# A cross-attention block on eight cores: contiguous input loads, more warming matmuls, and three moves on TensorE

### What does this kernel compute?

```python
x = x + xattn(layernorm(x), ctx, ctx, Wq, bq, Wk, bk, Wv, bv, Wo, bo)     # 16 heads of 16; x [8, 64, 256], ctx [8, 1601, 256]
x = x + attn(layernorm(x), ...)   # global layer with latent keys and values, then local layer; both causal, 64 tokens
x = x + ffn(layernorm(x), ...)    # 8 experts, top 1, times the router's weight

def xattn(q, k, v, ...):
    qh, kh, vh = split(q @ Wq + bq), split(k @ Wk + bk), split(v @ Wv + bv)
    scores = einsum('bhsd,bhtd->bhst', qh, kh) / sqrt(16)
    out = einsum('bhst,bhtd->bhsd', softmax(scores), vh)
    return merge(out) @ Wo + bo
# inside attn's global layer: latent = x @ kv_down; k = latent @ k_up; v = latent @ v_up
```

### What does the change do?

- Every weight is laid out by the host so that each partition's data is one run in memory, and one for each chunk of the context; `raw` holds the chunks one behind the other. `wkv` becomes `wk` and `wv`.
- x (twice, for both halves of the partitions) and the output bias come in the table of constants: x in its first part, the bias in its second. The separate loads of x and bias go; the down and up matrices come in one load. The late loads have another order.
- 16 warming matmuls in place of 13 at the start, and 3 more behind the transposes of x.
- ScalarE splits chunk 1 of the context right after the queries, ahead of the second key result of chunk 0.
- The row maxima and the identity that spreads them are fp32r.
- The product of the down and up matrices (UP) goes from before the spreading of the maxima to behind S step 7, into other banks.
- The first output projection goes from behind the third-last S step to behind the last one, and of the 6 filling matmuls there 1 is left.

```diff
-C_FIRST = C_BK + DC
+C_X = C_BK + DC
+C_FIRST = C_X + D
...
-    order += V(11, 12) + [("UP",), ("MB", 0)]
+    order += V(11, 12) + [("MB", 0)]
 
     late = [[("MH", n, f)] for n in (2, 3) for f in range(2)] + [[("MB", 1)]]
     for s in range(len(STEPS)):
-        order += [("S", s)] + (late[s] if s < len(late) else [])
+        order += [("S", s)] + (late[s] if s < len(late) else [("UP",)] if s == NP else [])
...
-        wkv = sb("wkv", [P, DC, 2 * D])
+        wk, wv = (sb(n, [P, DC, D]) for n in ("wk", "wv"))
...
-        raw = sb("raw", [P, DC, T])
+        bq_col, bk_col, bv_col = const[:, C_BQ:C_BK], const[:, C_BK:C_X], const[:, C_BV:C_NORM]
+        raw = sb("raw", [P, DC * T])
...
-        maxima, row_max = sb("maxima", [P, DC, PAIRS, NCH]), sb("row_max", [P, DC, PAIRS])
+        maxima, row_max = sb("maxima", [P, DC, PAIRS, NCH]), sb("row_max", [P, DC, PAIRS], F32R)
+        ident_r = sb("ident_r", [P, P], F32R)
...
-        mb_bank, s_bank, o_ps, out_ps, comb_ps = bank[0:2], banks[:, 2:8], bank[0:2], bank[6], bank[1]
+        mb_bank, s_bank, o_ps, out_ps, comb_ps = bank[0:2], banks[:, 2:8], bank[0:2], bank[6], bank[6:8]
...
+        def raw_part(n):
+            at = slice(DC * EDGES[n], DC * EDGES[n] + DC * width(n, real=True))
+            return at, raw[:, at].rearrange("p (c t) -> p c t", c=DC)
...
-            by_rows = "(c p) n -> p c n"
-
             def load_context(n):
-                c = cols(n, real=True)
-                sp.dma_start(raw[:, :, c], io["ctx_t"][:, c].rearrange("(c p) t -> p c t", p=P)).then_inc(ctx_loaded[n], 16)
-
-            sp.dma_start(x_in[0:NQ, :], io["x"]).then_inc(x_loaded, 16)
+                at = raw_part(n)[0]
+                sp.dma_start(raw[:, at], io["ctx_t"][:, at]).then_inc(ctx_loaded[n], 16)
+
             sp.dma_start(const[:, 0:C_FIRST], io["table"][:, 0:C_FIRST]).then_inc(first_loaded, 16)
             load_context(0)
-            sp.dma_start(wkv[:, :, 0:D], io["wk"].rearrange(by_rows, p=P)).then_inc(wk_loaded, 16)
-            sp.dma_start(wq[:], io["wq"].rearrange(by_rows, p=P)).then_inc(wq_loaded, 16)
+            sp.dma_start(wk[:].rearrange("p c n -> p (c n)"), io["wk"]).then_inc(wk_loaded, 16)
+            sp.dma_start(wq[:].rearrange("p c n -> p (c n)"), io["wq"]).then_inc(wq_loaded, 16)
             load_context(1)
-            sp.dma_start(wkv[:, :, D:2 * D], io["wv"].rearrange(by_rows, p=P)).then_inc(wv_loaded, 16)
+            sp.dma_start(wv[:].rearrange("p c n -> p (c n)"), io["wv"]).then_inc(wv_loaded, 16)
             load_context(2)
             load_context(3)
             sp.dma_start(const[:, C_FIRST:C_END], io["table"][:, C_FIRST:C_END]).then_inc(const_loaded, 16)
-            sp.dma_start(x_in[NQ:P, :], io["x"]).then_inc(x_twice, 16)
-            sp.dma_start(down_t[:], io["g_down_t"]).then_inc(up_loaded, 16)
-            sp.dma_start(up[:].rearrange("p h n -> p (h n)"), io["g_up"]).then_inc(up_loaded, 16)
-            sp.dma_start(bo_row[:], io["bo"].partition_broadcast(P)).then_inc(bo_loaded, 16)
-            sp.dma_start(wo_pad[:, :, 0:D], io["wo"].rearrange("(j p) n -> p j n", p=P)).then_inc(wo_loaded, 16)
-            sp.dma_start(gq[:].rearrange("p c h n -> p c (h n)"), io["g_wq"].rearrange(by_rows, p=P)).then_inc(gq_loaded, 16)
-            sp.dma_start(lqkv[:].rearrange("p c h n -> p c (h n)"), io["l_wqkv"].rearrange(by_rows, p=P)).then_inc(lqkv_loaded, 16)
+            sp.dma_start(wo_pad[:, :, 0:D], io["wo"].rearrange("p (j n) -> p j n", j=4)).then_inc(wo_loaded, 16)
+            sp.dma_start(down_up[:], io["g_down_up"]).then_inc(up_loaded, 16)
+            sp.dma_start(gq[:].rearrange("p c h n -> p (c h n)"), io["g_wq"]).then_inc(gq_loaded, 16)
             for i, name in enumerate(("g_wo", "l_wo")):
-                sp.dma_start(wo_lat[i][:, :, 0:D], io[name].rearrange("(f p) n -> p f n", p=P)).then_inc(wol_loaded, 16)
+                sp.dma_start(wo_lat[i][:, :, 0:D], io[name].rearrange("p (f n) -> p f n", f=2)).then_inc(wol_loaded, 16)
+            sp.dma_start(lqkv[:].rearrange("p c h n -> p (c h n)"), io["l_wqkv"]).then_inc(lqkv_loaded, 16)
             sp.dma_start(eb[:], io["expert_b"]).then_inc(router_loaded, 16)
-            sp.dma_start(ew[:], io["expert_w"].rearrange(by_rows, p=P)).then_inc(experts_loaded, 16)
+            sp.dma_start(ew[:].rearrange("p c n -> p (c n)"), io["expert_w"]).then_inc(experts_loaded, 16)
...
+            pool.wait_ge(first_loaded, 16)
+            pool.tensor_copy(ident_r[:], ident).then_inc(identr_ready, 1)
             split_lo(0, 0)
...
-            keep_clock(13, what=warm)
+            keep_clock(16, what=warm)
...
                 if c == 0:
+                    pe.wait_ge(identr_ready, 1)
                     pe.wait_ge(klo_ready, DC * NCH)
-                else:
-                    pe.wait_ge(up_ready, DC)
                 for g in range(PAIRS):
                     ins = pe.matmul(mb_bank[c][:, g * P:(g + 1) * P], row_max[:, c, g:g + 1].to_broadcast([P, P]),
-                                    ident, start=True, stop=True)
+                                    ident_r[:], start=True, stop=True)
...
-                pe.wait_ge(up_loaded, 32)
-                pe.wait_ge(klo_ready, DC * NCH)
+                pe.wait_ge(up_loaded, 16)
+                pe.wait_ge(m_taken, len(M_HALVES))
                 for c in range(DC):
-                    ins = pe.matmul(comb_ps[:, c * P:(c + 1) * P], down_t[:, c * P:(c + 1) * P],
-                                    up[:].rearrange("p h n -> p (h n)"), start=True, stop=True)
+                    at = slice(c * LAT, (c + 1) * LAT)
+                    ins = pe.matmul(comb_ps[c][:, 0:P], down_up[at, 0:P], down_up[at, P:2 * P], start=True, stop=True)
                 ins.then_inc(comb_full, 1)
...
                     turn_x()
+                    keep_clock(3, what=warm)
...
                     if s == len(STEPS) - 3:
+                        pe.wait_ge(up_ready, DC)
                         project_bias()
-                        project_out(0)
             halves = [slice(f * NQ, (f + 1) * NQ) for f in range(2)]
 
+            project_out(0)
             pe.wait_ge(small_ready, 2)
-            keep_clock(6)
+            keep_clock(1)
             project_out(1)
...
                     if item == ("K", 1, 0):
-                        split_hi(1)
                         act.wait_ge(wv_loaded, 16)
-                        act.activation(w_hi[:, :, D:2 * D], wkv[:, :, D:2 * D], ACT.Copy).then_inc(vhi_ready, 1)
+                        act.activation(w_hi[:, :, D:2 * D], wv[:], ACT.Copy).then_inc(vhi_ready, 1)
                     elif item == ("K", 1, 1):
                         split_hi(2)
                         split_hi(3)
                 elif item[0] == "QP":
                     keep_q()
+                    split_hi(1)
...
+    def rows_first(w):
+
+        return np.transpose(np.reshape(w, (-1, P, w.shape[1])), (1, 0, 2)).reshape(P, -1)
...
+    def by_chunks(a):
+
+        return np.concatenate([np.transpose(a[:, :, cols(n, real=True)], (1, 0, 2)).reshape(P, -1) for n in range(NCH)], 1)
+
+    def table(b):
+        t = shared["table"].copy()
+        t[:, C_X:C_FIRST] = np.concatenate([x[b], x[b]], 0)
+        return t
```

More of the change, by code:

```diff
@@ L61 @@
 C_RW = C_RB + E
-C_END = C_RW + DC * 2 * E
+C_BO = C_RW + DC * 2 * E
+C_END = C_BO + D
 def rope_table(base):
@@ L138, in perceiver @@
         ident = const[:, C_IDENT:C_HEAD]
-        x_in, x_bo, bo_row = (sb(n, [P, D]) for n in ("x_in", "x_bo", "bo_row"))
+        x_in, bo_row = const[:, C_X:C_FIRST], const[:, C_BO:C_END]
+        x_bo = sb("x_bo", [P, D])
         xn = sb("xn", [NQ, D])
@@ L143, in perceiver @@
         wq = sb("wq", [P, DC, D])
-        wkv = sb("wkv", [P, DC, 2 * D])
+        wk, wv = (sb(n, [P, DC, D]) for n in ("wk", "wv"))
         w_hi, w_lo = (sb(n, [P, DC, 2 * D], F32R) for n in ("w_hi", "w_lo"))
         wo_pad = sb("wo_pad", [P, 4, DM])
-        bq_col, bk_col, bv_col = const[:, C_BQ:C_BK], const[:, C_BK:C_FIRST], const[:, C_BV:C_NORM]
-        raw = sb("raw", [P, DC, T])
+        bq_col, bk_col, bv_col = const[:, C_BQ:C_BK], const[:, C_BK:C_X], const[:, C_BV:C_NORM]
+        raw = sb("raw", [P, DC * T])
         ctx_hi, ctx_lo = (sb(n, [P, DC, TP], F32R) for n in ("ctx_hi", "ctx_lo"))
@@ L165, in perceiver @@
         rb = const[:, C_RB:C_RW]
-        rw = const[:, C_RW:C_END].rearrange("p (c h e) -> p c h e", c=DC, h=2)
+        rw = const[:, C_RW:C_BO].rearrange("p (c h e) -> p c h e", c=DC, h=2)
         gq = sb("gq", [P, DC, 2, QH])
@@ L169, in perceiver @@
         w_lat = [sb(f"w_lat{i}", [P, DC, 2, QKV]) for i in range(2)]
-        down_t, up = sb("down_t", [LAT, D]), sb("up", [LAT, 2, 2 * GL * DH])
+        down_up = sb("down_up", [P, 2 * P])
         wo_lat = [sb(f"wo_lat{i}", [P, 2, DM]) for i in range(2)]
@@ L179, in perceiver @@
         x1 = sb("x1", [P, D])
-        free, taken = raw[:].rearrange("p c t -> p (c t)"), [0]
+        free, taken = raw, [0]
```

(66 more changed lines are left out.)

### What did one profiled run look like?

The page is one execution under the profiler, slowest core; times in us unless marked ns, Lnnn a source line. Parts: engine busy times, 40 slices in busy tenths (PEclk is TensorE's granted clock), DMA queues, the critical chain, the costliest instruction groups (busy, mean ns, idle before and its releaser), DMA issues.

```text
span 100.4 us, 2486 instructions; the slowest of 8 cores (98.0 to 100.4 us)
## 1 busy us (share of the span) xinstructions
PE 90.1 (90%) x1051; PEld 62.8 (63%) x1051; DVE 42.1 (42%) x100; ACT 42.0 (42%) x93; POOL 36.3 (36%) x56
## 2 busy tenths in 40 slices
PE   5944958999999999989999999999998999899980
PEld 2313946786979887977777889864455354535520
DVE  0216132567739859304457430007361136125820
ACT  5110162282255376396752666540554145314210
POOL 3002008529991000898999992000030041003000
PEclk9995555569999999999999999999999999999999
DMA  1779998889971000000000000000000000000001
GB/s 25 89 206 300 251 297 198 154 181 340 357 248 69 0 0 0 0 7 0 10 0 7 3 7 0 7 0 7 0 0 0 0 3 0 7 0 0 0 0 26
DMA packets 4651, 7.02 MB, mean 70 GB/s; under 512 B 344, under 2 KB 4384, under 8 KB 4384
## 3 DMA queue, kind: packets, MB, share of 16 engines
q1 hardware_dynamic: 4640, 6.86, 25.3%
HBM read 6.80 MB, written 0.07 MB: 68 GB/s over the span
## 4 chain that ended last, share of the span: by engine, by line
PE 75%; DVE 8%; DMA 6%; ACT 4%; issue 2%; SPq 2%; DVEq 0%
PE banks L445 13%; PE banks L509 10%; PE banks L459 9%; PE banks L534 7%; DMA wkv<-wk_dram 6%; PE banks L407 5%; PE banks L473 5%; PE banks L683 4%; DVE maxima L898 3%; PE banks L519 3%; PE banks L486 2%; PE banks L550 2%; PE banks L666 2%; PE banks L655 2%; PE banks L425 2%
## 5 line engine op out<-in xcount | busy, mean ns | idle before, releaser
L898 DVE TENSOR_REDUCE maxima<-banks 128x2 f32<-128x896 f32 (+2 forms) x16 | 15.3, 988 | 8.0 <-PE banks L473 8.0
L779 ACT ACTIVATE probs<-banks 128x1024 f32<-128x1024 f32 (+1 forms) x14 | 13.5, 962 | 7.4 <-PE banks L519 7.4
L314 POOL TENSOR_TENSOR ctx_lo<-raw,ctx_hi 128x448 fp32r<-128x448 f32 (+2 forms) x6 | 6.4, 1089 | 16.3 <-ACT ctx_hi L717 16.3
L407 PE MATMUL banks<-ident_b 128*128 128x512 bf16 x43 | 12.2, 381 | 0.0
L445 PE MATMUL banks<-ctx_hi,w_hi 128*128 128x448 f32 (+2 forms) x16 | 6.0, 467 | 4.4 <-DVE w_hi L867 3.0
L732 ACT ACTIVATE k_hi<-banks,const 128x448 fp32r<-128x448 f32 (+2 forms) x8 | 4.8, 596 | 12.3 <-PE banks L445 12.3
L885 DVE SCALAR_TENSOR_TENSOR k_lo<-banks,const,k_hi 128x448 fp32r<-128x448 f32 (+2 forms) x8 | 5.1, 634 | 9.2 <-ACT k_hi L732 9.2
L534 PE MATMUL banks<-probs,v 128*17 128x64 f32 (+1 forms) x416 | 8.3, 220 | 0.3 <-ACT probs L779 0.3
L459 PE MATMUL banks<-w_hi,ctx_hi 128*128 128x256 f32 (+1 forms) x26 | 8.1, 310 | 0.0
L534 PEld LDWEIGHTS banks<-probs,v 128*17 128x17 f32 (+1 forms) x416 | 6.1, 97 | 2.6 <-issue 1.7
L459 PE MATMUL banks<-w_lo,ctx_hi 128*128 128x256 f32 (+1 forms) x26 | 7.5, 288 | 0.0
(11 more groups left out here) (173 smaller groups left out, 167.8 us busy)
## 6 DMA issues: line engine op xcount, KB each, us to landing
ew<-expert_w_dram SPq DMA_DIRECT2D x1, 2048.0 KB, 12.5
raw<-ctx_t_dram SPq DMA_DIRECT2D x2, 448.0 KB, 9.4
wo_pad<-wo_dram SPq DMA_DIRECT2D x1, 512.0 KB, 13.1
raw<-ctx_t_dram SPq DMA_DIRECT2D x1, 449.0 KB, 10.6
lqkv<-l_wqkv_dram SPq DMA_DIRECT2D x1, 384.0 KB, 13.4
raw<-ctx_t_dram SPq DMA_DIRECT2D x1, 256.0 KB, 5.2
wkv<-wk_dram SPq DMA_DIRECT2D x1, 256.0 KB, 6.0
wq<-wq_dram SPq DMA_DIRECT2D x1, 256.0 KB, 6.8
```

Source lines behind the costliest of these rows:

```text
L314: pool.tensor_tensor(ctx_lo[:, e, c], raw[:, e, c], ctx_hi[:, e, c].bitcast(F32), ALU.subtract).then_inc((lo0_ready, lo1_ready)[e], 1)
L407: pe.matmul(idle, what[:], what[:].unsqueeze(1).to_broadcast([P, 4, P]), start=True, stop=True)
L779: act.activation(probs[s % PR][0:r, :, 0:n].rearrange("p h t i q -> p h t (i q)"), s_bank[0:r, s % SC * 2:s % SC * 2 + 2, 0:n * HALF * NQ] ...
L898: dve.tensor_reduce(maxima[:, c, 2 * f:2 * f + 2, n], max_banks(c, n, f)[:, :, 0:width(n, real=True)], AX.X, ALU.max).then_inc(m_taken, 1)
```

### How long did it take before?

| | |
|---|---|
| measured time, median of 3 | 102.28 us (101.55 to 109.18) |
| profiled execution, its own time | 102.14 us |
| its span, slowest core (7) | 100.4 us, granted TensorE clock 0.931 |
| its span, shortest core (2) | 98.0 us, granted TensorE clock 0.965 |
| busy: TensorE / VectorE / ScalarE / GpSimd | 90.1 / 42.1 / 42.0 / 36.3 us |
| DMA | 7.02 MB in 4651 packets, 4384 of them under 2 KB |

### What was predicted before the run?

The front was taken to wait for bytes, then run TensorE at half clock. Savings of 2.0 + 1.9 + 1.4 + 1.0 less 0.5 gave 5.8 us off 102.3, so 96.5 us; range 94.3 to 99.6.

### What happened to the run time?

The kernel now needs 6.6% less time.

The changed kernel took 95.34 us, median of 4 (95.28 to 95.36); the kernel before took 102.38 us beside it (lowest 101.55). The ratio is 0.934, with a 95% interval of 0.928 to 0.939: 6.6% shorter, inside the range forecast and past its likeliest value of 96.5.

What follows compares the result with a forecast made beforehand.

Steps and rivals of the forecast that it cites:

- The clock: TensorE at the front: warming closes the idle stretch before the weights, not surely the one before chunk 1; 1.9 us saved.
- Earlier bytes and earlier split: Front: longer runs, no separate x load and warming bring key weights and chunk 1 earlier, ScalarE splits sooner; 2.0 us saved.
- The spreading of the maxima in fp32r: On the chain, twice, 1.16 us each in fp32: one pass replaces several, half a microsecond or less each; 1.4 us saved together.
- The latent product: 0.71 us weight product, formerly in the shadow of VectorE's last maxima, moves into a stretch that TensorE bounds; 0.5 us added.
- The first output projection: 1.02 us amid the last attention steps moves behind them, standing in for five warming matmuls; 1.0 us saved.
- The way to the other side: First load late, clock falls before chunk 1, warming blocks ready work: 101.4 us; chance of a result within 2%: 0.08.

### Why was the prediction right in the direction and the range, and which steps missed?

The main cause of the measured 6.6%, and its largest single part, is that TensorE no longer loses its clock around the wait for the first weights. In the kernel before, the granted clock lay near 0.5 (1.2 GHz) from about 8 to 20 us of the span, behind an idle stretch of 3 us, and was back at 1.0 (2.4 GHz) from 22.5 us; in the changed kernel it stays at 1.0 there. With nothing but warming matmuls added to the kernel before, the clock stayed whole, chunk 2's key projection began at 23.63 us instead of 26.72, and the kernel took 98.96 us against 101.39, 2.7% by the ratio. Within one execution of the changed kernel with layout, warming and split all put back, a core that kept the clock took 14.3 us from its first key matmul to chunk 2, and a core that lost it 17.0 us. The Trainium skill, "TensorE: Matmul & The Clock Gate", section "HAM oscillation — how this bites in real kernels", tells of the same pattern, a wait for a load that sends TensorE back to half clock before its next burst of matmuls; the trace of the kernel before agrees, with 0.50 behind a wait of 2.97 us for the key weights.

Step by step:

- **The clock, forecast at 1.9 us, and its largest miss.** The prediction held that warming would close the idle stretch ahead of the key weights, but not surely the one ahead of chunk 1, and so counted 1.9 of the 2.8 us that it put on half clock (2.3 in chunk 1, 0.5 or so in chunk 0). This step failed. The second stretch was short: TensorE idled for 0.69 us there, and the clock stayed. And half clock had cost more than 2.8 us in the traced execution: with filling alone added to the kernel before, the time from the first key matmul to chunk 2 fell from 17.57 to 14.10 us, 3.47 us. Some 2.0 of them lay in chunk 0 and the queries (6.32 against 4.28 us), four times what the forecast had there, and 1.4 behind. By the median of all executions the filling gave 2.4 us. The size of the term was wrong, not its direction.
- **Earlier bytes and earlier split, forecast at 2.0 us.** With the clock's 3.47 us taken from the 5.07 us that are saved up to the start of chunk 2, 1.6 us are left: 0.93 for the earlier start of the first key matmul, and 0.67 for the split. The forecast named longer runs first. The key weights' load took 5.85 us after 5.97; it came 0.9 us earlier since one load less was issued ahead of it and the issues were shorter, which moved its own start by 0.79 us. Other runs bear this out: over the eight cores the load took 5.1 to 5.7 us on average in the five kernels with two runs of 1 KB, and 4.9 to 5.4 in the three with one of 2 KB. The Trainium skill, "DMA: Bandwidth & Descriptors", section "Specifications", asks for transfers of 512 B at least for the full rate; the weights' runs were 1 KB already, and the trace agrees, as twice that changed the load by 0.12 us. The split of chunk 1 ahead of a key result is worth 0.7 us of TensorE's idle time with the clock held; put back alone, the kernel took 96.38 us instead of 95.34. Where the clock is lost it is worth more: with layout and warming put back the kernel took 97.80 us, and with the split put back too 99.52.
- **The spreading of the maxima in fp32r, forecast at 1.4 us for two.** It gave 1.0: the chain's piece went from 1.16 to 0.66 us. Half as many matmul records, 4 in place of 8, each still 275 ns from start to end: what is saved is the 0.125 us between the starts of two of them, (1.16 - 0.66) / 4, four times over. The forecast had each at half a microsecond or less, which leaves too little for what stays.
- **The latent product, forecast to add 0.5 us.** It added 0.22 us: four matmul records on the chain behind others that were already flowing. The 0.71 us of the timeline before, on which the forecast rested, took in the last record from start to end (0.27 us) and four starts one after another. In the changed kernel the records begin in pairs, at 53.46 and 53.57 us, since the two products now lie on different halves of the partitions. The prediction had not seen this.
- **The first output projection, forecast to save 1.0 us.** It saved 1.02 us: it runs while VectorE sums and divides, in the place of filling matmuls. With layout, warming and split put back, the three later moves together measured 99.52 us against 101.39, 1.9%; the two traces say 1.8 us, where the forecast had 1.9. This near hit is partly luck: 0.4 us too much for the maxima and 0.3 too much for the latent product cancel.
- **The way to the other side.** The prediction feared that the first load, with x in it twice, would come late, that the clock would fall all the same ahead of chunk 1, and that the added warming would stand in front of ready work. The first load came at 3.3 us, where x had come at 2.9 and the table at 4.6; as ScalarE needs both, it began on x at 4.0 us instead of 4.6. And the clock held. The third happened in part: on two cores of the changed kernel the warming held the first key matmul back by some 0.5 us (on one, the weights were ready at 7.38 us and it began at 8.03). On the slowest core it did not; TensorE idled for 0.27 us there. With the shorter warming put back, two executions took 94.9 us and two 96.7 and 96.8. That the first two beat the changed kernel's 95.3 us is not shown to be the price of the added warming: their key weights came up to 0.5 us earlier on the slowest core, and by the ratio to the kernel before they gain nothing (0.935 against 0.934).

The trace's sum for the slowest cores is 0.9 us for the earlier start, 3.5 for the clock, 0.7 for the split and 1.8 for the later steps, together the 6.9 us between the spans. It takes one traced execution of the kernel before, in which half clock cost more than usual. By the medians it is 2.7% for the clock and 1.9% for the later steps, which leaves 2.0% of the 6.6% for the earlier bytes and the earlier split. This rest is uncertain by up to 1%, as the kernel before was slower by that much beside the changed kernel (102.38 us) than beside the others (101.4 us). The parts are not independent either. With the layout put back alone the kernel lost 1.4 points; with the warming alone it lost 0.2 in two executions and 2.0 in two; with both it lost 3.0 (97.80 us), and all cores lost the clock for a while. With the clock held, the layout and the separate load of x cost some 0.5 us of the span; what the longer runs alone are worth was not measured.

### What carries over to other kernels?

Where TensorE waits for the first loads, look at the granted clock behind the wait before counting bytes: here two cores of one program began their first key matmul 0.85 us apart and chunk 2 3.6 us apart, since one kept the clock and the other lost it. What brings the load forward, what fills the wait and what shortens the next wait all push on the same clock, so each looks cheap to leave out alone; test them together too. The early split was worth 0.7 us with the clock held and 1.7 us with it lost. Filling past the arrival holds ready work back (on one core here the first key matmul began 1.8 us after its weights were ready, with 0.14 us the usual), but it costs the kernel only where it does so on the slowest core, which sets the time.

For a small product on the chain, count starts and not durations: halving the matmul records of four 128-column products took 0.5 us off 1.16, not half of it; and four records put amid others that flow, begun in pairs, cost 0.22 us here.

### What did the runs show of the hardware that was not expected?

- Single cores can lose the clock, and not a whole die. With the layout alone put back, the trace shows one core at 0.982 and 94.8 us and the seven others at 0.99 or more and at most 94.1. With the warming alone put back, two of four executions had it whole on every core, or nearly (94.86 and 94.88 us); in the others one core had 0.957 and the kernel took 1.9 us longer.
- The same length of idle time did not decide alike everywhere. Ahead of their first key projection one core went through 1.86 us of idle time at full clock (warming alone put back) and another through 1.43; others lost it after 1.85 and 1.92 us, and one after 0.88 and 0.57 us in short succession (layout and warming put back). One lost it later, behind idle times of 1.40 and 0.59 us in chunk 1 (with the split put back). So no safe length can be read from these runs.
- Doubling the run of each partition from 1 KB to 2 KB left a 256 KB load at 5.85 us after 5.97 on the slowest cores, in a queue that was busy with others; the start of its issue moved by 0.8 us, and that counted.
- Two fp32 products of 64 rows each, on different halves of the partitions and into different banks, began their records at the same time (two at 53.46 us, two at 53.57); on the same rows they had begun one after another, 0.11 to 0.22 us apart.
